# The last attention's loop: which slot turns the maxima, makes keys and output rows, and weighs the tokens

**Profile.** The page is one execution under the profiler, slowest core; times in us unless marked ns, Lnnn a source line. Parts: engine busy times, 40 slices in busy tenths (PEclk is TensorE's granted clock), DMA queues, the critical chain, the costliest instruction groups (busy, mean ns, idle before and its releaser), DMA issues.

```text
span 406.0 us, 7363 instructions
## 1 busy us (share of the span) xinstructions
PE 340.7 (84%) x2972; PEld 207.8 (51%) x2972; DVE 267.2 (66%) x537; ACT 176.6 (44%) x366; POOL 68.7 (17%) x144
## 2 busy tenths in 40 slices
PE   1595389996987886979998999999999999998760
PEld 0472265462464544835866465555555555554550
DVE  4685779996053484320043679989989998937587
ACT  2475329315274411000004166767676766661320
POOL 4773000007020010000000001121212121225023
PEclk9957679999899896689999999999999999999965
DMA  7800000000122000000000000000000000000000
GB/s 270 336 1 2 0 1 0 2 0 11 36 95 93 2 1 3 2 0 0 2 0 2 2 1 2 2 2 3 2 2 2 2 2 2 2 2 0 2 0 27
DMA packets 4902, 9.27 MB, mean 23 GB/s; under 512 B 2306, under 2 KB 2690, under 8 KB 4482
## 3 DMA queue, kind: packets, MB, share of 16 engines
q1 hardware_dynamic: 4868, 8.79, 6.0%
HBM read 8.51 MB, written 0.54 MB: 22 GB/s over the span
## 4 chain that ended last, share of the span: by engine, by line
PE 66%; DVE 21%; DMA 4%; ACT 3%; issue 2%; SPq 2%; POOL 1%; DVEq 0%; POOLq 0%; ACTq 0%
PE ps L1142 17%; PE ps L1163 9%; PE ps L1115 8%; PE ps L962 5%; DMA x<-mix_shifted 3%; PE ps L840 3%; PE ps L1154 3%; SPq L453 2%; PE ps L1148 2%; PE ps L1136 2%; PE ps L1009 2%; DVE arena L1707 1%; DVE wT L1369 1%; PE ps L1034 1%; PE ps L931 1%
## 5 line engine op out<-in xcount | busy, mean ns | idle before, releaser
L1614 DVE TENSOR_REDUCE negm<-ps 128x2 f32<-128x512 f32 x128 | 85.7, 676 | 18.5 <-PE ps L1142 17.3
L774 ACT ACTIVATE probT<-ps 128x512 f32<-128x512 f32 x128 | 69.5, 594 | 39.8 <-PE ps L1148 39.7
L1148 PE MATMUL ps<-zmax,wq 32*128 32x256 f32 x512 | 75.7, 400 | 0.0
L1142 PE MATMUL ps<-wq,zr 32*128 32x256 f32 x512 | 75.4, 400 | 0.0
L1142 PEld LDWEIGHTS ps<-wq,zr 32*128 32x128 f32 x512 | 47.4, 184 | 27.6 <-DVE negm L1614 14.9
L1148 PEld LDWEIGHTS ps<-zmax,wq 32*128 32x128 f32 x512 | 47.9, 184 | 2.2 <-issue 1.2
L577 POOL TENSOR_TENSOR o<-raw,recipT 128x256 f32<-128x256 f32 x32 | 23.6, 736 | 122.2 <-DVE recipT L1636 102.0
L1163 PE MATMUL ps<-probT,zp 128*32 128x256 f32 x512 | 40.5, 389 | 0.8 <-ACT raw L780 0.8
L840 PE MATMUL ps<-inv,pack_c 128*128 128x512 f32 (+2 forms) x104 | 37.0, 495 | 0.9 <-DVE stat L1338 0.9
L1115 PE MATMUL ps<-u,arena 128*128 128x512 f32 (+42 forms) x128 | 31.6, 409 | 1.1 <-DVE u L1592 1.1
L1115 PEld LDWEIGHTS ps<-u,arena 128*128 128x128 f32 x128 | 21.5, 194 | 11.4 <-issue 6.6
(11 more groups left out here) (334 smaller groups left out, 569.1 us busy)
## 6 DMA issues: line engine op xcount, KB each, us to landing
pack_p<-in_p SPq DMA_DIRECT2D x1, 1372.5 KB, 10.9
fwd<-in_fwd SPq DMA_DIRECT2D x1, 1024.0 KB, 8.6
inv<-in_inv SPq DMA_DIRECT2D x1, 1024.0 KB, 13.4
fwd<-mix_shifted SPq DMA_DIRECT2D x4, 256.0 KB
x<-mix_shifted SPq DMA_DIRECT2D x4, 256.0 KB
kq_fwd<-in_kq_fwd SPq DMA_DIRECT2D x1, 768.0 KB, 6.5
mphi<-in_mphi SPq DMA_DIRECT2D x1, 512.0 KB, 11.4
pack_c<-in_c SPq DMA_DIRECT2D x1, 351.5 KB, 4.8
```

The costliest lines, as they stand in the source:

```text
L774: nc.scalar.activation(probT3[:, h % 8, :], ps[:, 3 + h % 3, :], ACT.Exp, scale=float(C) ** -0.5).then_inc(sem("exp3"), 1)
L1142: return mm(ps[:, h % 3, t * N:(t + 1) * N], zr[r, q // 4 * N + t * P:q // 4 * N + (t + 1) * P], wq[r, q % 8, :], start=True, stop=True, t ...
L1148: return mm(ps[:, 3 + h % 3, c * N:(c + 1) * N], wq[r, q % 8, c * P:(c + 1) * P], zmax3[r, q % 2, :], start=True, stop=True, tile_position ...
L1614: V.tensor_reduce(negm[:, h // 4 % 2, :, 32 * (h % 4)], ps[:, h % 3, :].rearrange("p (t n) -> p t n", t=2), AX_X, ALU.max, negate=True).th ...
```

**Old kernel.**

- time before, median of 3 runs: 411.65 us (405.76 to 412.06)
- profiled execution: time, span: 407.79 us, 406.0 us
- TensorE busy over the span: 340.7 us (84%)
- VectorE busy: 267.2 us (66%)
- ScalarE busy: 176.6 us (44%)
- in 255 to 275 us of the span, inside the loop: TensorE, VectorE, ScalarE busy: 19.98, 18.22, 13.96 of 20 us
- granted TensorE clock in that stretch: 1.00 of full speed

**Task.**

```python
def _L3_attn_ref(x, Wk, Wq, Wv, Wu, bu):
    ...
    q = (x @ Wq).reshape(b, t, h, e)
    k = (x @ Wk).reshape(b, t, h, e)
    v = (x @ Wv).reshape(b, t, h, e)
    scale = e ** (-0.25)
    q = q * scale
    k = k * scale
    dot = jnp.einsum('bthe,bshe->bhts', q, k)
    att = jax.nn.softmax(dot, axis=-1)
    out = jnp.einsum('bhts,bshe->bthe', att, v).reshape(b, t, h * e)
    return out @ Wu + bu
...
t = t + _L3_attn_ref(_ln_t(t), ...)
```

**Change tried.** The second half of the weighing moves from the even slot to the odd slot, behind the first. The turn of the maxima moves one slot ahead, from odd to even slots, and with it the sum of maxima and tokens on VectorE. Keys move from slots 4 and 6 of each eight to slots 5 and 7, and output rows from slot 2 to slot 3 of each eight (one slot later for the same batch). On VectorE the reciprocal of the sums moves from the even slot to the odd one, between its two reductions, and the spreading of the reciprocals goes behind the second reduction. No operation is added or left out.

```diff
--- before.py
+++ after.py
@@ -249,7 +249,7 @@
 
 PAIRS, QUADS3 = B * HEADS3 // 2, B * HEADS3 // 4
 LAG = 5
-WEIGHED3, OUT3 = LAG + 2, LAG + 13
+WEIGHED3, OUT3 = LAG + 2, LAG + 14
 
 
 def columns(shapes):
@@ -798,8 +798,8 @@
                     weigh(2 * (k - LAG) + 1)
                 if k % 8 == 0 and k // 8 + 1 < B:
                     high_tokens(k // 8 + 1)
-                if k % 8 in (4, 6) and k // 8 + 1 < B:
-                    keys(k // 8 + 1, k % 8 // 6)
+                if k % 8 in (5, 7) and k // 8 + 1 < B:
+                    keys(k // 8 + 1, k % 8 // 7)
                 if k % 8 == OUT3 % 8 and OUT3 <= k < PAIRS + LAG + 4:
                     out_rows((k - OUT3) // 8)
             load_table(ACT.Sqrt)
@@ -1227,26 +1227,25 @@
                     if k == LAG:
                         pe.wait_ge(sem("zp_ready"), 1)
                     keep_clock(7, 1, N)
-                if k % 2 and 0 <= (k - 3) // 2 < QUADS3:
-                    if k == 3:
+                if k % 2 == 0 and 0 <= (k - 2) // 2 < QUADS3:
+                    if k == 2:
                         pe.wait_ge(sem("keys_ready"), 2)
-                    if k % 8 in (5, 7) and k // 8 + 1 < B:
-                        pe.wait_ge(sem("keys_ready"), 2 * (k // 8) + 3 + k % 8 // 7)
+                    if (k - 1) % 8 in (5, 7) and (k - 1) // 8 + 1 < B:
+                        pe.wait_ge(sem("keys_ready"), 2 * ((k - 1) // 8) + 3 + (k - 1) % 8 // 7)
                     if (k - 1) % 8 == OUT3 % 8 and k > OUT3:
                         pe.wait_ge(sem("y3_ready"), (k - 1 - OUT3) // 8 + 1)
-                    turn_max((k - 3) // 2)
-                if k % 8 in (4, 6) and k // 8 + 1 < B:
-                    pe.wait_ge(sem("zmax3"), (k - 2) // 2)
-                    keys(k // 8 + 1, k % 8 // 6)
+                    turn_max((k - 2) // 2)
+                if k % 8 in (5, 7) and k // 8 + 1 < B:
+                    pe.wait_ge(sem("zmax3"), (k - 1) // 2)
+                    keys(k // 8 + 1, k % 8 // 7)
                 if k % 8 == OUT3 % 8 and OUT3 <= k:
-                    pe.wait_ge(sem("zmax3"), min((k - 2) // 2, QUADS3))
+                    pe.wait_ge(sem("zmax3"), min((k - 1) // 2, QUADS3))
                     out_rows((k - OUT3) // 8)
                 if k % 2 and 0 <= (k - WEIGHED3) // 2 < QUADS3:
                     if k == WEIGHED3:
                         pe.wait_ge(sem("zp_ones"), 1)
-                    weigh_tokens((k - WEIGHED3) // 2, 0)
-                if k % 2 == 0 and 0 <= (k - WEIGHED3 - 1) // 2 < QUADS3:
-                    weigh_tokens((k - WEIGHED3 - 1) // 2, 1)
+                    for c in range(2):
+                        weigh_tokens((k - WEIGHED3) // 2, c)
 
             keep_clock(4, 1, P)
             pe.wait_ge(sem("y3_ready"), B)
@@ -1645,15 +1644,15 @@
                     row_max(2 * k)
                 if 0 <= inverted < QUADS3:
                     if k % 2:
-                        spread_sums(inverted)
+                        invert_sums(inverted)
                     else:
                         turn_sums(inverted)
                 if k < PAIRS:
                     row_max(2 * k + 1)
-                if k % 2 and 0 <= (k - 3) // 2 < QUADS3:
-                    tokens_and_max((k - 3) // 2)
-                if k % 2 == 0 and 0 <= inverted < QUADS3:
-                    invert_sums(inverted)
+                if k % 2 == 0 and 0 <= (k - 2) // 2 < QUADS3:
+                    tokens_and_max((k - 2) // 2)
+                if k % 2 and 0 <= inverted < QUADS3:
+                    spread_sums(inverted)
                 if k % 8 == 1 and k // 8 + 1 < B:
                     low_tokens(k // 8 + 1)
             link(V.tensor_tensor(heads_of(sq[:, :]), heads_of(x4[:, :]), col["bu"].unsqueeze(1).to_broadcast([P, HH, C]), ALU.add))
```

**Estimate beforehand.** TensorE, waiting in even slots for VectorE's reduction, was taken as the bound: +8.2 us for pairs with keys or rows, +0.5 for others, perhaps half a microsecond of tail; about +9 on 411.65, taken as 419 us, 8 in 10 between 409 and 427.

**Outcome.** Run time went up by 3.0%.

The changed kernel takes 420.25 us (median of 4 runs, 419.27 to 421.53) against 409.49 us before (median of 4, 405.76 to 412.06): ratio 1.0296, 95% interval 1.0192 to 1.0400. It is slower, by about 11 us; whether by more or less than 2% the interval leaves open. Ratios are taken over fast runs alone, which here leaves out the 412.06 us, over 1.5% above the fastest run of the kernel before. The profiled execution took 419.53 us.

The account below looks back on a forecast made before the run.

Parts of the forecast that it names:

- main step: Even slot with only the turn: the next slot's second head waits 1.14 us for the reduction; slot at least 1.90 us.
- The prediction's other way: Loop: blocks overlap more, the reduction's answer does not bind; 0.14 us saved for 32 pairs, near 407 us; faster: 0.08.
- The saved switch of shape: Weighing in the odd slot: two halves together take an estimated 1.0 us instead of 1.14.
- The keys' wait: Odd slot: TensorE reaches keys after about 2.98 us, the maxima's sum comes at 3.17; 0.19 us more lost.
- A pair with output rows: Even and odd slot together: 4.17 us before, as with keys, becoming 4.60, 0.43 more.
- A pair with neither keys nor rows: Even and odd slot together: from about 3.9 to 4.0 us, +0.5 us in all.
- The count: Loop: 19 of 28 full pairs have keys or rows and lose 0.43 us each, +8.2 us.
- The longer tail: End of the loop: adds perhaps half a microsecond.
- VectorE's reduction as the answer: Even slot: the next slot's second head waits for the first head's reduction, 1.14 us from the last score start.

**Why the prediction came out as it did.**

The prediction gave 419 us; 420.25 was measured. Its main step, that an even slot with only the turn in it uncovers a wait, was what the runs showed; some terms beside it were off. That the number lies so close is in part luck: about 9 us were added to 411.65 and the total put down to 419, while the measured rise is 10.8 us, from 409.49. In the profiles 0.93 us of the rise came ahead of the loop, in code that is the same.

**The main cause.** The second half of the weighing was the work that TensorE did in the even slot while the banks of that slot's score block (its score matmuls, 0.77 us from first to last start) were being freed. Between one block's last start and the next block's second head lie at least 1.14 us, called the answer: VectorE's reduction starts 0.39 us after the block's last start, and the head starts 0.75 us after that. Before, with the turn still in the odd slot, drain (the 0.30 us from a block's last start to the first start of other work), turn and half a weighing took 1.24 us there, from 254.91 to the next block at 256.15, and covered the answer:

```profile
254.91 0.37 PE L1148 MATMUL ps<-zmax,wq 32*128 32x256 f32 x1
255.21 0.44 PE L1154 MATMUL ps<-pack_c,negm 128*128 128x128 f32 x2
255.58 0.64 PE L1163 MATMUL ps<-probT,zp 128*32 128x256 f32 x8
```

After, the even slot has only drain and turn, 0.67 us, and 0.47 us are lost: the block behind it lasts 1.23 us from first to last start instead of 0.77. With the second half of the weighing alone put back into the even slot, the kernel took 410.3 us, 1.0043 of before (0.9993 to 1.0093). With the two halves put together alone, the kernel before became 1.0279 times as long. Two idle matmuls that made the even slot 0.49 us fuller left its pair (an even and an odd slot) at 4.60 us. So the cause is the moved half weighing; the moved turn, keys, rows and VectorE order by themselves cost 0.9 us of the loop, out of 10.8. The prediction's other way, that the answer does not bind and only a saved switch counts (407 us), falls with this.

**The saved switch of shape.** Two halves of the weighing one behind the other save one change of TensorE's tile shape. Estimated at 1.0 us for both instead of 1.14; measured 1.00. The 0.14 us are real, and small beside the 0.47.

**The keys' wait.** The prediction priced the wait of keys and output rows for VectorE's sum of maxima at 0.19 us; they started 0.49 us after the block instead of 0.30. With the sum put ahead of VectorE's second reduction of the even slot that wait was gone, the pair fell from 4.60 to 4.41 us, and the kernel took 416.1 us. Part of this wait was there before (keys at 0.39 us), rows had none (0.30).

**The pairs in sum.** With keys: 0.47 of uncovered answer, 0.10 more of the keys' wait, less 0.14 for the switch: 0.43, as measured (4.17 to 4.60). With output rows: 0.47 + 0.19 - 0.14 = 0.52 (4.08 to 4.60). With neither, 0.25 of the answer had been uncovered before already, as half a weighing alone stood in the even slot (the next block lasted 1.02 us instead of 0.77), so that pair lost little (0.47 - 0.25 - 0.14 = 0.08; four such pairs lost 0.06):

```profile
257.80 0.48 PE L1142 MATMUL ps<-wq,zr 32*128 32x256 f32 x1
...
258.82 0.37 PE L1148 MATMUL ps<-zmax,wq 32*128 32x256 f32 x1
```

**Terms that were off.** A pair with output rows was taken as 4.17 us before; the trace has 4.08, so it lost 0.52, not 0.43. A pair with neither keys nor rows was put at about 4.0 after and measured 4.10 in six of these ten pairs. In one slot of eight ScalarE does the next batch's tokens (260.92) before it copies the last weighing out, and the weighing waits for that copy. The timeline of the kernel after, there:

```profile
260.92 0.51 ACT L763 ACTIVATE own<-zr,pack_c 128x256 fp32r<-128x256 f32 x1
...
261.32 0.37 ACT L780 COPY raw<-ps 128x256 f32<-128x256 f32 x1
...
261.42 0.37 PE L1148 MATMUL ps<-zmax,wq 32*128 32x256 f32 x1
...
261.84 1.07 PE L1163 MATMUL ps<-probT,zp 128*32 128x256 f32 x16
```

The copy starts at 261.32 and ends at 261.69, and the weighing starts at 261.84, 0.42 us after the block's last start. In all six pairs it starts 0.15 us after the copy's end. In the four pairs without keys, rows and such tokens it starts 0.30 us after the block, and they take 3.96 to 3.98 us. The count was off too: 18 of the 28 pairs in slots 8 to 64 have keys or rows, not 19. Over slots 8 to 64 this makes 12 x 0.43 for keys, 6 x 0.52 for rows, 6 x 0.19 and 4 x 0.06 for the others: 9.7 us, against 8.7 predicted and 9.67 measured (113.58 us before, 123.25 after). The longer tail, put at perhaps 0.5 us, took 0.66, and slots 0 to 8 another 0.48.

**What was read too narrowly.** The prediction named VectorE's reduction as the answer that the even slot waits for. It does come last, but a second one is close behind: the second head's scores less maxima need a bank that ScalarE's exponential frees. With the reduction read over half of its columns in even slots, 0.27 us shorter, the score block became only 0.06 us shorter, since these scores then waited for the exponential (begun 0.44 us after the block's last start, bank free 0.56 us later, 1.00 in all against 1.14). The same cut in odd slots gave 0. So of the 0.47 us this cut won back only 0.06.

**How the profile hides this wait.** The waits view of the kernel after (engine, line, what it waited for: us in total, times, longest):

```profile
ACT probT L774 <- PE ps L1148: 59.4, 56, 11.0
DVE negm L1613 <- PE ps L1142: 30.5, 36, 3.5
...
PEld ps L1142 <- DVE negm L1613: 11.4, 44, 0.8
```

TensorE's score loads show 11.4 us of waiting for the reductions in 170 us of the loop and its edges, less than the 14.9 of before. In the staggered block the first two heads already run, so the engine counts as busy while the other two stand. The change shows instead in the engines that wait for TensorE and in the length of the block itself, 1.23 us instead of 0.77. ScalarE's exponentials waited 59.4 us for the scores and VectorE's reductions 30.5; before it was 39.7 and 17.3. Of the 59.4, one wait of 11.0 us lies ahead of the first exponential; before, ScalarE spent 10.0 us there waiting for keys, under another row. Over slots 8 to 64 alone the waits are 43.1 and 22.8 us, against 34.6 and 9.1.

**What to carry to other kernels.**

In a loop where one engine fills buffers that others must empty, count the work between one use of a buffer and the next against the whole answer, from the last start to the release (here 1.14 us), slot by slot: work that seems free to move may be what covers that answer. A saved switch (0.14 us) is no gain if the slot that it leaves becomes shorter than the answer. And before shortening the answer, look for the second one that comes just behind it.

**What the runs showed of the hardware.**

The code ahead of the loop, the same in all these kernels, did not take the same time in each execution. The loop's first score came at 223.16 us in the profile of the kernel before and at 228.34 in that of the kernel with only the halves put together. The windows view of the first and then of the second, in 180 to 205 us, where TensorE works alone:

```profile
180.00:205.00 25.00, 25.00 (x104) 17.50 (x103) 0.00 (x0) 0.00 (x0) 0.00 (x0) 1.00 0.00 1
```

```profile
180.00:205.00 25.00, 25.00 (x74) 14.59 (x73) 0.00 (x0) 0.00 (x0) 0.00 (x0) 0.90 0.00 0
```

The granted clock (the number behind GpSimd's) was 1.00 in one and 0.90 in the other. That does not make the 5.2 us alone: 3.5 us of it had come by a VectorE copy at 160.53 us in the first and 164.04 in the second, and 2.2 by another at 57.31 and 59.53. In those first 60 us the slower execution had the higher granted clock, 1.00 against 0.74. What made these first microseconds stays open. From 228 to 374 us of the span, which holds slots 8 to 64, the granted clock was 1.00 in all eight traces, and pairs of one kind and kernel agreed to about 0.02 us, but for a few near the loop's ends. So pair lengths told small terms apart that the medians could not.
